# Attention and feed-forward block: the evictions of four products move from VectorE to ScalarE and GpSimd

**Profiler page.** The page is one execution under the profiler, slowest core; times in us unless marked ns, Lnnn a source line. Parts: engine busy times, 40 slices in busy tenths (PEclk is TensorE's granted clock), DMA queues, the critical chain, the costliest instruction groups (busy, mean ns, idle before and its releaser), DMA issues.

```text
span 872.0 us, 15633 instructions
## 1 busy us (share of the span) xinstructions
PE 788.1 (90%) x4955; PEld 235.8 (27%) x4957; DVE 691.3 (79%) x796; ACT 616.5 (71%) x1181; POOL 172.4 (20%) x291
## 2 busy tenths in 40 slices
PE   7488999999989899999988899999998999899976
PEld 4012222322322123322322223322232223222323
DVE  7689888898888688898878778889888988888212
ACT  3027878778777677778767777768877787778861
POOL 3000301330022402521030500613021200212021
PEclk9569999999999899999999999999999999999999
DMA  3750000082230000064212000026222000000000
GB/s 114 177 121 2 2 2 15 1 189 39 40 88 2 3 2 1 27 138 91 40 54 39 2 2 2 26 46 145 39 44 59 1 2 3 26 3 2 2 25 12
DMA packets 26131, 35.46 MB, mean 41 GB/s; under 512 B 5376, under 2 KB 14336, under 8 KB 26048
## 3 DMA queue, kind: packets, MB, share of 16 engines
q1 hardware_dynamic: 26048, 34.42, 17.5%
HBM read 18.94 MB, written 15.47 MB: 39 GB/s over the span
## 4 chain that ended last, share of the span: by engine, by line
PE 68%; DVE 13%; ACT 7%; issue 6%; DMA 3%; POOL 2%; SPq 1%; POOLq 0%; ACTq 0%; DVEq 0%
PE pv_bank L427 26%; PE score_bank L396 23%; DVE neg_max L734 9%; ACT probs L616 7%; PE row_bank L413 6%; PE row_bank L523 4%; PE score_bank L516 3%; DMA stacked_max<-max_row 1%; PE score_bank L458 1%; PE pv_bank L492 1%; PE row_bank L474 1%; DMA q_op<-stacked_max 1%; PE row_bank L450 1%; PE score_bank L446 1%; DVE stats L653 1%
## 5 line engine op out<-in xcount | busy, mean ns | idle before, releaser
L734 DVE TENSOR_REDUCE neg_max<-row_bank 128x1 f32<-128x1024 f32 x512 | 617.0, 1222 | 124.5 <-PE row_bank L413 117.7
L616 ACT ACTIVATE probs<-score_bank 128x512 f32<-128x512 f32 x1024 | 549.6, 599 | 164.3 <-PE score_bank L396 161.5
L413 PE MATMUL row_bank<-k_op,q_op 51*128 51x512 bf16 x1024 | 331.2, 395 | 31.8 <-DVE neg_max L734 19.0
L396 PE MATMUL score_bank<-q_op,k_op 54*128 54x512 bf16 x1024 | 327.9, 386 | 31.3 <-ACT probs L616 21.1
L427 PE MATMUL pv_bank<-probs,v_cur 128*32 128x512 f32 x2048 | 275.1, 609 | 0.7 <-ACT probs L616 0.7
L396 PEld LDWEIGHTS score_bank<-q_op,k_op 54*128 54x128 bf16 x1024 | 72.9, 93 | 352.7 <-ACT probs L616 313.9
L413 PEld LDWEIGHTS row_bank<-k_op,q_op 51*128 51x128 bf16 x1024 | 69.9, 94 | 85.7 <-DVE neg_max L734 69.2
L806 POOL CAST max_parts<-neg_max 128x16 bf16<-128x16 f32 x32 | 6.3, 196 | 368.1 <-DVE neg_max L734 368.1
L427 PEld LDWEIGHTS pv_bank<-probs,v_cur 128*32 128x32 f32 x2048 | 40.4, 108 | 82.7 <-issue 57.4
L596 ACT ACTIVATE max_row<-score_bank 48x128 bf16<-48x128 bf16 x32 | 8.4, 262 | 41.5 <-PE score_bank L480 41.5
L523 PE MATMUL row_bank<-wt,hid 128*128 128x128 f32 x256 | 36.2, 286 | 1.2 <-ACT hid L606 0.8
(11 more groups left out here) (96 smaller groups left out, 400.6 us busy)
## 6 DMA issues: line engine op xcount, KB each, us to landing
q_op<-stacked_q SPq DMA_DIRECT2D x32, 192.0 KB
k_op<-stacked_k SPq DMA_DIRECT2D x32, 192.0 KB
stacked_q<-q_parts SPq DMA_DIRECT2D x16, 192.0 KB, 2.9
stacked_k<-k_parts SPq DMA_DIRECT2D x16, 192.0 KB, 3.0
xT<-x_t SPq DMA_DIRECT2D x4, 512.0 KB, 4.7
stacked_q<-q_parts SPq DMA_DIRECT2D x16, 128.0 KB, 3.0
stacked_k<-k_parts SPq DMA_DIRECT2D x16, 128.0 KB, 3.1
resid_in<-x SPq DMA_DIRECT2D x8, 256.0 KB, 2.8
```

The lines of the kernel that those rows point to most:

```text
L396: nc.tensor.matmul(bank[:], k_op[rows, 2 * g + pair, c * P:(c + 1) * P], q_op[rows, 2 * g + pair, qh * HALF:(qh + 1) * HALF], start=True, ...
L413: mm = nc.tensor.matmul(half_of(bank, kh), q_op[r:r + KB, 2 * g + pair, q0:q0 + P], half_of(k_op[r:r + KB, 2 * g + pair], kh), start=True, ...
L616: nc.scalar.activation(probs[:, c % PROBS_RING, hh, :], bank[:], ACT.Exp).then_inc(S["score_read"], 1)
L734: nc.vector.tensor_reduce(neg_max[:, unit % 2, hh, t:t + 1], bank[:], AX_X, ALU.max, negate=True).then_inc(S["row_read"], 1)
```

**Old kernel.**

- time, median of 3 (lowest to highest): 878.02 us (872.95 to 879.47)
- profiled execution: time, span: 873.74 us, 872.0 us
- busy: TensorE, VectorE, ScalarE, GpSimd: 788.1, 691.3, 616.5, 172.4 us
- VectorE on the banks of `norm`: 8.0 (reciprocal) and 9.3 us (multiply), 32 each
- VectorE on the banks of `wo`, `ffn2`, `v`: 5.5 us (8), 9.1 us (32), 5.4 us (8)
- a ScalarE copy of a bank of 128x512 (`oT`): 605 ns
- chain that ended last: TensorE 68%, VectorE 13%, ScalarE 7%

**Reference program.**

```python
# x: (4, 1024, 128) f32, 16 heads of 8
q, k, v = split(x @ Wq.T + bq), split(x @ Wk.T + bk), split(x @ Wv.T + bv)
cross_kv = cross(k @ Wks.T + bks, v @ Wvs.T + bvs)
scores = (q @ k.T + (q @ Wqs.T + bqs) @ cross_kv.T) * temp
x = layernorm(x + (softmax(scores) @ v) @ Wo.T + bo)
x = layernorm(x + relu(x @ W1 + b1) @ W2 + b2)      # 128 -> 512 -> 128
```

**Change tried.** The banks of `norm`, `wo`, `ffn2` and `v` are taken from the score ring. ScalarE copies each to SBUF (`o_raw`, `wo_raw`, `y_raw`, `v_next`), and the arithmetic is done from there: one reciprocal for a half on VectorE, the multiplication, the additions and the value bias on GpSimd. The closing tail keeps the old form. Many jobs get another step; `split` 0 goes from (1, 5) to (1, 9), `stats1` from (1, 1) to (1, 7), and the store of the result, issued by the SyncE queue, from (3, 7) to (3, 13).

```diff
-    jobs = {(0, 0): [("resid", half)], (0, 14): [("oT", half)], (1, 0): [("wo", half)], (1, 1): [("stats1", half)],
-            (1, 12): [("x1T", half)], (3, 7): [("stats2", half)]}
-    for t, at in enumerate(((0, 4), (0, 6), (0, 8), (0, 12))):
-        jobs[at] = [("norm", (half, t))]
-    for c, at in enumerate(((1, 14), (2, 0), (2, 2), (2, 4))):
-        jobs[at] = [("ffn1", (half, c))]
-    for t, at in enumerate(((3, 0), (3, 2), (3, 4), (3, 6))):
-        jobs[at] = [("ffn2", (half, t))]
+    jobs = {(0, 0): [("resid", half)], (0, 13): [("divide", half)], (1, 0): [("oT", half)], (1, 4): [("wo_staged", half)],
+            (1, 6): [("wo_stats", half)], (1, 7): [("stats1", half)], (2, 0): [("x1T", half)],
+            (3, 7): [("stats2", half)], (3, 13): [("store_out", half)]}
+    for t, at in enumerate((4, 6, 8, 12)):
+        jobs[0, at] = [("norm_staged", (half, t))]
+    for n, at in enumerate((2, 4, 6, 8)):
+        jobs[2, at] = [("ffn1", (half, n))]
+    for t, at in enumerate((0, 2, 4, 6)):
+        jobs[3, at] = [("ffn2_staged", (half, t))]
...
-           (1, 2): [("q", 0)], (1, 4): [("q", 1)], (1, 5): [("split", 0)], (1, 6): [("ac", 0)], (1, 8): [("ac", 1)],
-           (2, 6): [("bd", 0)], (2, 8): [("bd", 1)], (2, 12): [("k", 0)], (2, 14): [("k", 1)],
-           (3, 8): [("k", 2)], (3, 12): [("k", 3)], (3, 13): [("split", 1)], (3, 14): [("kbias", 0)], (3, 15): [("split", 2)],
-           (4, 0): [("v", 0)], (4, 2): [("v", 1)],
-           (4, 14): [("store", 0), ("store_kb", 0)], (4, 15): [("store", 1)], (5, 4): [("store", 2)], (5, 6): [("store", 3)]}
+           (1, 2): [("q", 0)], (1, 6): [("q", 1)], (1, 8): [("ac", 0)], (1, 9): [("split", 0)], (1, 12): [("ac", 1)],
+           (2, 12): [("bd", 0)], (2, 14): [("bd", 1)], (3, 8): [("k", 0)], (3, 12): [("k", 1)], (3, 14): [("k", 2)],
+           (4, 0): [("k", 3)], (4, 1): [("split", 1)], (4, 2): [("kbias", 0)], (4, 9): [("split", 2)],
+           (4, 14): [("v", 0), ("store", 0), ("store_kb", 0)], (4, 15): [("store", 1)], (5, 2): [("v", 1)],
+           (5, 4): [("store", 2)], (5, 6): [("store", 3)]}
...
# ScalarE
+                    elif kind == "norm_staged":
+                        bank = filled((kind, i))
+                        heads = bank.rearrange("p (h r) -> p h r", r=VW)
+                        nc.scalar.activation(o_raw[:, i[1]], heads[:, :, 0:HD + 1],
+                                             ACT.Identity).then_inc(S["score_read"], 1)
+                    elif kind == "wo_staged":
+                        bank = filled((kind, i))
+                        nc.scalar.activation(wo_raw[:], by_tile(bank), ACT.Identity).then_inc(S["score_read"], 1)
+                    elif kind == "ffn2_staged":
+                        bank = filled((kind, i))
+                        nc.scalar.activation(y_raw[:, i[1], :], bank[:, 0:D], ACT.Identity).then_inc(S["score_read"], 1)
...
# VectorE
+                    elif kind == "divide":
+                        dve.wait_ge(S["score_read"], seg.after("score", ("norm_staged", (i, HT - 1))))
+                        nc.vector.reciprocal(recip[:], o_raw[:, :, :, HD]).then_inc(S["sums_inverted"], 1)
+                    elif kind == "wo_stats":
+                        dve.wait_ge(S["wo_added"], seg.after("wo_added", ("wo_staged", i)))
+                        statistics(range(HT // 2))
...
# GpSimd
+                    elif kind == "divide":
+                        pool.wait_ge(S["sums_inverted"], seg.after("recip", (kind, i)))
+                        alone(pool)
+                        nc.gpsimd.tensor_tensor(o_tok[:].rearrange("p t (h d) -> p t h d", d=HD), o_raw[:, :, :, 0:HD],
+                                                recip[:].unsqueeze(3).broadcast_to([P, HT, H, HD]),
+                                                ALU.mult).then_inc(S["o_divided"], 1)
+                    elif kind == "wo_staged":
...
+                        nc.gpsimd.tensor_tensor(pre_ln[:], wo_raw[:], resid_bo[:], ALU.add).then_inc(S["wo_added"], 1)
+                    elif kind == "ffn2_staged":
...
+                        nc.gpsimd.tensor_tensor(pre_ln[:, t, :], y_raw[:, t, :], x1_b2[:, t, :],
+                                                ALU.add).then_inc(S["y_added"], 1)
```

More of the change, by code:

```diff
@@ L58 @@
     "kbias": {"score": 1},
-    "v": {"row": 1},
+    "v": {"score": 1},
     "split": {"split": 1, "pool_step": 3},
@@ L67 @@
     "norm": {"row": 1, "dve_step": 1},
+    "norm_staged": {"score": 1},
+    "divide": {"recip": 1, "o_tok": 1},
     "warm": {},
@@ L70 @@
     "wo": {"row": 1},
+    "wo_staged": {"score": 1, "wo_added": 1},
+    "wo_stats": {},
     "stats1": {"dve_step": 1, "ln_stats": 1, "pool_step": 2, "ln1": 1, "x1_b2": 1},
@@ L74 @@
     "ffn2": {"row": 1},
-    "stats2": {"dve_step": 1, "ln_stats": 1, "pool_step": 2, "out": 1, "out_stored": 16},
+    "ffn2_staged": {"score": 1, "y_added": 1},
+    "stats2": {"dve_step": 1, "ln_stats": 1, "pool_step": 2, "out": 1},
+    "store_out": {"out_stored": 16},
 }
@@ L78 @@
          "staged", "max_split", "max_stored", "shift0", "shift1", "resid", "resid_bo", "ln_stats", "ln1", "x1_b2", "out",
-         "out_stored", "dve_step", "pool_step")
+         "out_stored", "recip", "o_tok", "wo_added", "y_added", "dve_step", "pool_step")
 LOAD_DMAS, LOAD_KB_DMAS, SHIFT_DMAS, STORE_DMAS = 4, 2, 2, 6
@@ L118, with last_tail_jobs @@
+    return jobs
+def last_tail_jobs(half):
+    return ([("resid", half)] + [("norm", (half, t)) for t in range(HT)] + [("oT", half), ("wo", half), ("stats1", half),
+            ("x1T", half)] + [("ffn1", (half, c)) for c in range(FC)] + [("ffn2", (half, t)) for t in range(HT)]
+            + [("stats2", half), ("store_out", half)])
 PROJECT = {(0, 0): [("x_load", 0)],
-           (1, 2): [("q", 0)], (1, 4): [("q", 1)], (1, 5): [("split", 0)], (1, 6): [("ac", 0)], (1, 8): [("ac", 1)],
-           (2, 6): [("bd", 0)], (2, 8): [("bd", 1)], (2, 12): [("k", 0)], (2, 14): [("k", 1)],
@@ L203, in closing_steps @@
 def closing_steps():
-    steps = [Step(jobs=j) for _, j in sorted(tail_jobs(1).items())]
+    steps = [Step(jobs=[job]) for job in last_tail_jobs(1)]
     at = [n for n, step in enumerate(steps) if ("x1T", 1) in step.jobs][0]
@@ L318, in build @@
         attn = sb("attn", [P, 2, GROUPS, HALF], F32)
+        o_raw = sb("o_raw", [P, HT, H, HD + 1], F32)
+        wo_raw = sb("wo_raw", [P, HT, D], F32)
+        y_raw = sb("y_raw", [P, HT, D], F32)
         recip = sb("recip", [P, HT, H], F32)
@@ L351, in build @@
               "shift1_loaded", "resid_loaded", "resid_biased", "ln_stats", "rstd_ready", "ln1_done", "x1_biased", "out_ready", "out_stored",
-              "dve_step", "pool_step")}
+              "sums_inverted", "o_divided", "wo_added", "y_added", "dve_step", "pool_step")}
         group_stored = [S[f"group{g}_stored"] for g in range(GROUPS)]
@@ L470, in job @@
                             pe.wait_ge(S["w_rest"], 16)
-                        bank = by_tile(row_slot((kind, i))[:, 0:HALF])
+                        bank = by_tile(score_slot((kind, i)))
                         for t in range(HT):
@@ L474, in job @@
                             mm = nc.tensor.matmul(bank[:, t, :], xT[:, at:at + P], W("wvT"), start=True, stop=True)
-                        mm.then_inc(S["row_filled"], 1)
+                        mm.then_inc(S["score_filled"], 1)
                     elif kind == "max_rows":
@@ L488, in job @@
                         mm.then_inc(S["row_filled"], 1)
+                    elif kind == "norm_staged":
+                        half, t = i
+                        wait(pe, S["attn_saved"], seg.after("saved", GROUPS - 1 if half == 0 else -1))
+                        bank = by_tile(score_slot((kind, i)))
+                        for g in range(GROUPS):
+                            mm = nc.tensor.transpose(bank[:, g, :], attn[:, half, g, t * P:(t + 1) * P], W("ident"))
+                        mm.then_inc(S["score_filled"], 1)
                     elif kind == "warm":
@@ L493, in job @@
                     elif kind == "oT":
-                        wait(pe, S["row_read"], seg.after("row", ("norm", (i, HT - 1))))
+                        if seg.closing:
+                            wait(pe, S["row_read"], seg.after("row", ("norm", (i, HT - 1))))
+                        else:
+                            wait(pe, S["o_divided"], seg.after("o_tok", ("divide", i)))
                         bank = score_slot((kind, i))
@@ L505, in job @@
                         mm.then_inc(S["row_filled"], 1)
+                    elif kind == "wo_staged":
+                        wait(pe, S["score_read"], seg.after("score", ("oT", i)))
+                        bank = by_tile(score_slot((kind, i)))
+                        for t in range(HT):
+                            mm = nc.tensor.matmul(bank[:, t, :], oT[:, t * P:(t + 1) * P], W("woT"),
+                                                  start=True, stop=True)
```

(72 more changed lines are left out.)

**Effect.** The kernel now needs 4.2% less time.

| kernel | time, us, median (lowest to highest) | profiled execution, us | ratio to before, 95% |
|---|---|---|---|
| before | 877.95 (872.95 to 879.47) | 873.74, span 872.0 | |
| after | 838.66 (837.66 to 840.5) | 837.66, span 835.8 | 0.958 (0.9549 to 0.9611) |

The account below looks back on a forecast made before the run. TensorE was taken to bound the middle of the kernel, but not alone, with VectorE and ScalarE mostly waiting for it. The terms summed to 878 - 9 - 4 - 6 + 3 = 862 us, 851 to 874 in 8 of 10 cases.

Parts of the forecast that it names:

- The stall behind GpSimd, 9 us: Unit 1 of the two middle batches: TensorE's wait for GpSimd's split of the maxima goes, 9 us gained in both.
- The store ahead of the maxima's DMA, 4 us: SyncE's queue: the 2.5 us wait for the maxima's rows behind the store goes, with a weaker one, about 4 us.
- VectorE's ring, 6 us: About 35 us of VectorE's work leaves its ring, most of it under TensorE's work; 6 us gained.
- ScalarE's copies, +3 us: ScalarE takes on 26 us of copies, mostly into idle time; 3 us charged in the last batch, where it is tighter.
- The way to the other side: TensorE waits 0.3 us at each of 71 score-ring copies, GpSimd stalls maxima elsewhere: about 890 us; over 1% slower, 0.10.

**Why the prediction was right in direction and too small.**

I had forecast 862 us (851 to 874) from a sum of four terms; 838.66 us were measured, outside the range. What the four were, and what they measured:

- **The stall behind GpSimd, 9 us: right.** In unit 1 of the two middle batches TensorE waited 2.9 us for the split of the maxima, which stood behind the split of q in GpSimd's queue, and then ran at a granted clock of 0.50 (1.2 GHz) for some steps, with matmuls of 0.60 instead of 0.39 us. With the split of q alone moved by four steps the kernel took 867.87 us against 875.12, and each of the two units became 4.7 us shorter.
- **The store ahead of the maxima's DMA, 4 us: wrong in the larger of its two waits.** The wait of 2.5 us that the waits of the kernel before put down to a DMA is as long after, at the same step, and is called "issue" there: that last step took 4.51 us before and 4.52 after. The DMA was not what ended it: the maxima's rows were sent 2.8 us ahead of the waiting product before, 7.2 us ahead after. The wait stands where the loop over the middle batches goes round; that the loop is its cause was not tried. At the ends of the first batch and of the middle batch's second run the last step became 0.4 and 1.2 us shorter (2.55 to 2.16, 3.44 to 2.19), 1.6 us in all; whether by the store's move alone was not tried.
- **VectorE's ring, 6 us: the step that failed.** I priced what leaves the ring as VectorE's work ("about 35 us of VectorE's work leaves its ring, but most of that was under TensorE's work"), and the work was indeed nearly free: 18.6 us of it put back at the 28 steps with a normalisation, without a slot, cost the kernel 2.9 us. What cost time there was the slot that each job takes in the ring. With the steps of the jobs alone changed the kernel took 861.84 us, with the rings changed too 838.66: 23 us, nearly four times the term. Of these, 16.5 us belong to the normalisation (855.12 us with it alone put back), 6.7 to the other three products, for which slot and work were not tried apart.
- **ScalarE's copies, +3 us: right in size, by luck in its reason.** I charged them as work of ScalarE where it is the tighter engine. The last unit and the closing tail together are 2.4 us longer after (51.15 to 53.57), all of it in the four pairs of steps of the last unit that have a second feed-forward product, 2.94 us before and 3.54 after. A copy takes 0.28 us there, and before each of these products TensorE's weight load now waits about 1 us for the exponentials, which free the banks of the score ring. So by the rows this is a slot too; no run tried it alone. The first of the four, before and after:

```profile
821.34 0.97 PEld L523 LDWEIGHTS row_bank<-wt,hid 128*128 128x128 f32 x8 [0.29 <-issue]
...
783.41 0.97 PEld L565 LDWEIGHTS score_bank<-wt,hid 128*128 128x128 f32 x8 [0.89 <-ACT probs L674]
```

- **Not in the sum:** the new steps of the jobs other than the split of q, 6 us (867.87 to 861.84), of which the 1.6 us above are a part.

**The main cause of the gain**, 23 of the 39 us, is thus the change of rings, and for the 16.5 us of the normalisation the runs show what it saves: the slots of VectorE's ring. That ring has two banks, each for one tile of maxima (and each as large as two banks of PSUM). A foreign job, that is one that is no tile of maxima, takes the second bank when it stands between two tiles, and the next tile cannot be begun until the reduction of the one before has ended. TensorE's next score product stands behind that tile in its program, so it goes out later too, and ScalarE's exponentials with it. A copy of one column (0.15 us on VectorE) in such a slot, added to the kernel after at the 28 steps with a normalisation, brought it from 838.66 to 855.13 us, the same as the whole normalisation; 0.66 us of VectorE's work at each of the same steps without a slot brought it only to 841.59. ScalarE's ring, with three banks, takes the normalisation at less: 2.94 us for the pair of steps around it instead of 3.49. That the third bank is the reason was not tried. The Trainium skill (Perfetto Trace Analysis, Optimization Strategy) says that a gap which keeps recurring on the engine that should be saturated can mean that there is no SBUF or PSUM left for the next tile. This trace agrees: 0.74 us before the maxima's weight load in a pair of steps with a normalisation, before the change. The Trainium skill (PSUM — Partial Sum Buffer, Specifications) counts eight banks of 2 KiB in a partition; the kernel's own tensors fill them, 4 for the maxima, 3 for the scores, 1 for the products with the values, so that a third tile of maxima has no room.

**Where it could have been read beforehand.** TensorE's matmuls for the maxima waited 19.0 us for VectorE's reductions in the trace before, and by that the ring looks cheap. But in these traces the matmul is not the first to wait; its weight load is. From the waits of the weight loads, before:

```profile
PEld row_bank L413 <- DVE neg_max L734: 69.2, 134, 2.2
```

and after:

```profile
PEld row_bank L430 <- DVE neg_max L800: 42.8, 79, 2.2
```

The difference of 26 us is close to the 23 us that the change of rings brought. The two need not be equal, since a load may wait while a product is still running. And 42.8 us of it stayed, so beforehand the row could only have shown that far more than 6 us was at stake, not how much of it would go.

**The way to the other side** that I had named, 0.3 us for each of the 71 copies in the score ring and new stalls of GpSimd, came about only for the copies in the four pairs of the last unit, at 0.6 us each. No wait of TensorE after names GpSimd, and over the whole kernel the score products' weight loads waited 321.5 us for ScalarE's exponentials against 313.9, 7.6 us more where 71 copies at 0.3 us would have made 21.

**What to carry to other kernels.**

Price a job in a ring of buffers by the slot it takes, not by the work it gives: in a ring of two, a foreign job between two tiles makes the ring one deep for a moment, and the wait is that for the tile before, however short the job (0.15 us of work here cost 0.57 us a time). Move such jobs to the ring with more depth or more slack, even if the arithmetic then takes more instructions on other engines, and look for the places where that ring has no slack: in the last unit the same move cost 0.6 us a job. And look for the wait at the first instruction that meets it: on TensorE that was the weight load here, not the matmul.

**What had not been expected of the hardware.**

The first unit differs between the profiled executions, and the granted clock with it. With the steps alone moved, the first unit took 30.0 us in the profiled execution, against 25.0 before. Its stretches of 5 us (busy us of TensorE, its weight loads, VectorE, ScalarE and GpSimd with their instructions; then granted clock, DMA share, GB/s):

```profile
55.00:60.00 5.00, 3.23 (x18) 1.00 (x16) 3.15 (x3) 1.25 (x3) 0.00 (x0) 1.00 0.36 111
60.00:65.00 5.00, 4.35 (x14) 1.12 (x14) 3.26 (x4) 2.61 (x6) 0.00 (x0) 0.62 0.00 1
65.00:70.00 5.00, 4.49 (x18) 0.73 (x18) 3.37 (x4) 1.40 (x4) 0.00 (x0) 0.50 0.00 0
70.00:75.00 5.00, 4.52 (x19) 0.88 (x18) 3.01 (x3) 1.64 (x4) 0.00 (x0) 0.52 0.00 0
```

The clock rose to 1.00 (2.4 GHz), and after a stretch in which TensorE was busy for 3.23 of 5 us fell back to 0.50 (1.2 GHz) for some 13 us; in the profiled executions before and after it stayed at 1.00 there. Executions of one kernel differ in the same way: the one with the normalisation put back took 860.83 us in an execution with a mean granted clock of 0.969 and 853.75 in one with 0.976. So a single time of these kernels can be 5 us off for what its first unit met, and the comparisons of sums over pairs of steps above leave that unit out.
